# One layer-1 chunk of a DLRM tower kernel in three split passes instead of one f32 matmul

## The diff under test

Chunk 0 of layer 1 is taken out of the plain f32 matmuls. ScalarE copies `z[:, 0, :]` to f32r (`zq_hi`) at step 5, GpSimd subtracts that from `z[:, 0, :]` (`zq_lo`), and TensorE multiplies the halves in three f32r passes at step 16, behind chunks 1 to 3 at steps 7, 9 and 11. GpSimd's subtraction for unit `unit + 2` stands in its program behind the first tree level of the second pair of unit `unit`. VectorE cuts the filter of this chunk into `f0q_hi` and `f0q_lo` once. The first unit's layer 1 stays as it was.

```diff
-AT_LAYER1 = [7, 9, 11, 13, 18]
+AT_LAYER1 = {7: 1, 9: 2, 11: 3, 16: 0, 18: LAST}
+AT_PART, AT_PART_F0 = 5, 6
...
+            def lower_part(unit):
+                pool.wait_ge(zq_hi_done, unit)
+                nc.gpsimd.tensor_tensor(zq_lo[:, :], z[:, 0, :], zq_hi[:, :].bitcast(f32),
+                                        ALU.subtract).then_inc(zq_lo_done, 1)
+
             def add_up(unit, u, pair, staged=None, tiles=2):
...
                     nc.gpsimd.tensor_tensor(t[:, :, 0:half, :], t[:, :, 0:half, :], t[:, :, n - half:n, :],
                                             ALU.add).then_inc(pool_chain, 1)
                     level += 1
+                    if pair == 1 and n == TREES[1][0][0] and unit + 2 < UNITS:
+                        lower_part(unit + 2)
                     pool.wait_ge(pool_chain, unit * LEVELS_PU + level)
...
+
+            lower_part(1)
...
             def layer1(unit, c, first=False):
-                if c == 0 and not first:
+                if c == 1 and not first:
                     pe.wait_ge(z1_added, unit)
                     pe.wait_ge(lo_done, unit)
                     pe.wait_ge(hi_done, unit)
-                if c < LAST:
+                if c == 0 and not first:
+                    pe.wait_ge(f0q_lo_done, 1)
+                    pe.wait_ge(zq_hi_done, unit)
+                    nc.tensor.matmul(cur_ps[:, :], f0q_hi[:, :], zq_hi[:, :], start=False, stop=False)
+                    nc.tensor.matmul(cur_ps[:, :], f0q_lo[:, :], zq_hi[:, :], start=False, stop=False)
+                    pe.wait_ge(zq_lo_done, unit)
+                    nc.tensor.matmul(cur_ps[:, :], f0q_hi[:, :], zq_lo[:, :], start=False, stop=False)
+                elif c < LAST:
                     part = [lo_c <= c < hi_c for lo_c, hi_c in PARTS].index(True)
                     pe.wait_ge(products, unit * NP + part + 1)
-                    nc.tensor.matmul(cur_ps[:, :], f0[:, c, :], z[:, c, :], start=(c == 0), stop=False)
+                    nc.tensor.matmul(cur_ps[:, :], f0[:, c, :], z[:, c, :],
+                                     start=(c == (0 if first else 1)), stop=False)
...
-                            layer1(unit + 1, AT_LAYER1.index(q))
+                            layer1(unit + 1, AT_LAYER1[q])
...
+            def upper_part(unit):
+                act.wait_ge(products, unit * NP + 1)
+                act.wait_ge(cur_done, unit)
+                nc.scalar.copy(zq_hi[:, :], z[:, 0, :]).then_inc(zq_hi_done, 1)
...
+                        if look and q == AT_PART:
+                            upper_part(unit + 1)
...
+                        if unit == 0 and q == AT_PART_F0:
+                            dve.wait_ge(f0_folded, 2)
+                            nc.vector.tensor_copy(f0q_hi[:, :], f0[:, 0, :]).then_inc(f0q_hi_done, 1)
+                        if unit == 0 and q == AT_PART_F0 + 4:
+                            dve.wait_ge(f0q_hi_done, 1)
+                            nc.vector.tensor_tensor(f0q_lo[:, :], f0[:, 0, :], f0q_hi[:, :].bitcast(f32),
+                                                    ALU.subtract).then_inc(f0q_lo_done, 1)
```

More of the change, by code:

```diff
@@ L110, in tower @@
         zp = sb("zp", [P, W], f32r)
+        zq_hi = sb("zq_hi", [P, W], f32r)
+        zq_lo = sb("zq_lo", [P, W], f32r)
+        f0q_hi = sb("f0q_hi", [P, FEATS], f32r)
+        f0q_lo = sb("f0q_lo", [P, FEATS], f32r)
         f1_hi = sb("f1_hi", [P, FIELDS * FEATS], f32r)
@@ L220, in tower @@
         products = sem("products")
+        zq_hi_done = sem("zq_hi_done")
+        zq_lo_done = sem("zq_lo_done")
+        f0q_hi_done = sem("f0q_hi_done")
+        f0q_lo_done = sem("f0q_lo_done")
         hi5_done = sem("hi5_done")
```

## What the kernel has to compute

```python
e = jnp.stack([tbl_0[ids[:, 0]], ..., tbl_31[ids[:, 31]]], axis=1)   # (512, 32, 32)

def _cin_forward(inputs, filters):
    x0 = prev = inputs
    outs = []
    for W in filters:                       # filter_0: 1024 -> 128, filter_1: 4096 -> 128
        z = jnp.einsum('bhd,bmd->bhmd', x0, prev)
        b, h, m, d = z.shape
        z = z.reshape(b, h * m, d)
        cur = jax.nn.relu(jnp.einsum('bpd,pn->bnd', z, W[0]))
        prev = cur
        outs.append(cur)
    return jnp.sum(jnp.concatenate(outs, axis=1), axis=-1)

h = jnp.concatenate([_cin_forward(e, (filter_0, filter_1)), dense_ctx], axis=1)
h = jnp.maximum(h @ W_top1 + b_top1, 0.0)
h = jnp.maximum(h @ W_top2 + b_top2, 0.0)
y = h @ W_top3
```

## Where the time went without the edit

| | |
|---|---|
| time, median of 3 runs | 895.15 us (894.91 to 895.43) |
| the profiled execution | 895.08 us, span 893.3 us |
| granted TensorE clock | 0.998 of full speed |
| PE (TensorE matmul) busy | 863.4 us, 97% of the span |
| VectorE (DVE) busy | 780.1 us, 87% |
| GpSimd (POOL) busy | 691.9 us, 77% |
| ScalarE (ACT) busy | 666.4 us, 75% |
| chain that ended last, by engine | PE 91%, DVE 4%, POOL 2%, others 1% or less |
| the chain, by line | PE y_ps L471, L472, L473 25% each; PE cur_ps L401 13%; PE cur_ps L404 1% |

### One profiled run, no edit

How to read it: one execution, slowest core, us unless ns; L and a number is a source line. 1 busy time by engine, 2 the same in 40 slices (tenths; PEclk the granted TensorE clock), 3 DMA queues, 4 the chain that set the end, 5 groups by cost and what they waited for, 6 DMA issues and landing times.

```text
span 893.3 us, 14038 instructions
## 1 busy us (share of the span) xinstructions
PE 863.4 (97%) x3574; PEld 654.1 (73%) x3574; DVE 780.1 (87%) x2345; ACT 666.4 (75%) x2224; POOL 691.9 (77%) x384
## 2 busy tenths in 40 slices
PE   4699899999999999999999999999999999999998
PEld 2477677777777777777777777777777777777784
DVE  7689988888989888899988888998888988988883
ACT  6477687778787777778787777778777778777783
POOL 6228989997687999999667999998776678666782
PEclk9999999999999999999999999999999999999999
DMA  7312332122222321222222122332211222222000
GB/s 208 115 41 71 81 82 79 49 50 67 76 77 80 81 61 43 69 74 79 77 77 72 44 56 74 80 82 80 77 43 47 66 78 77 78 77 66 12 1 0
DMA packets 49198, 61.42 MB, mean 69 GB/s; under 512 B 11589, under 2 KB 23649, under 8 KB 49122
## 3 DMA queue, kind: packets, MB, share of 16 engines
q1 hardware_dynamic: 45410, 58.66, 23.4%
q0 software_dynamic: 3712, 1.91, 1.5%
HBM read 56.46 MB, written 4.07 MB: 68 GB/s over the span
## 4 chain that ended last, share of the span: by engine, by line
PE 91%; DVE 4%; POOL 2%; issue 1%; DMA 1%; ACT 1%; DVEq 0%
PE y_ps L471 25%; PE y_ps L473 25%; PE y_ps L472 25%; PE cur_ps L401 13%; POOL rows L332 2%; DVE scaled L820 2%; PE cur_ps L404 1%; PE y_ps L514 1%; DMA rows<-tbl,ids_all 1%; DVE z L719 1%; DVE sums L828 0%; PE y_ps L433 0%; PE a_ps L391 0%; DVE wt_dp L696 0%; DVE z L667 0%
## 5 line engine op out<-in xcount | busy, mean ns | idle before, releaser
L634 ACT ACTIVATE scaled<-y_ps,x 128x128 f32<-128x128 f32 x2048 | 586.4, 375 | 168.2 <-PE y_ps L473 164.8
L820 DVE SCALAR_TENSOR_TENSOR scaled<-y_ps,x,scaled 128x128 f32<-128x128 f32 x2048 | 564.9, 344 | 86.1 <-PE y_ps L473 80.3
L358 POOL TENSOR_TENSOR scaled<-scaled 128x2048 f32<-128x2048 f32 (+2 forms) x192 | 530.9, 2765 | 124.0 <-DVE scaled L820 93.1
L471 PE MATMUL y_ps<-f_hi,cur_hi 128*128 128x512 f32 x1024 | 453.0, 442 | 5.2 <-DVE scaled L820 3.5
L473 PE MATMUL y_ps<-f_hi,cur_lo 128*128 128x512 f32 x1024 | 400.5, 391 | 0.0
L472 PE MATMUL y_ps<-f_lo,cur_hi 128*128 128x512 f32 x1024 | 400.2, 391 | 0.0
L471 PEld LDWEIGHTS y_ps<-f_hi,cur_hi 128*128 128x128 f32 x1024 | 192.7, 188 | 74.7 <-DVE scaled L820 34.5
L472 PEld LDWEIGHTS y_ps<-f_lo,cur_hi 128*128 128x128 f32 x1024 | 192.8, 188 | 64.8 <-issue 29.8
L473 PEld LDWEIGHTS y_ps<-f_hi,cur_lo 128*128 128x128 f32 x1024 | 192.5, 188 | 41.4
L401 PE MATMUL cur_ps<-z,f 128*128 128x512 f32 x256 | 131.2, 595 | 1.4 <-DVE z L667 0.7
L332 POOL DMA_INDIRECT rows<-tbl,ids_next x96 | 91.7, 955 | 27.0 <-issue 18.1
(11 more groups left out here) (85 smaller groups left out, 222.0 us busy)
## 6 DMA issues: line engine op xcount, KB each, us to landing
b_rows<-xt_dram SPq DMA_DIRECT2D x248, 128.0 KB, 2.6
a_rows<-xt_dram SPq DMA_DIRECT2D x124, 64.0 KB, 1.9
b_rows<-xt_dram SPq DMA_DIRECT2D x124, 64.0 KB
xt_dram<-xt SPq DMA_DIRECT2D x62, 64.0 KB
rows<-tbl,ids_next POOLq DMA_INDIRECT x96
wt_sb<-wt SPq DMA_DIRECT2D x2, 512.0 KB, 5.3
scaled<-tbl SPq DMA_DIRECT2D x8, 112.0 KB
scaled<-tbl SPq DMA_DIRECT2D x4, 140.0 KB
```

What stands on the lines that cost most here:

```text
L358: nc.gpsimd.tensor_tensor(t[:, :, 0:half, :], t[:, :, 0:half, :], t[:, :, n - half:n, :], ALU.add).then_inc(pool_chain, 1)
L471: nc.tensor.matmul(bank, hi, f1_hi[:, cols], start=True, stop=False)
L634: mul = nc.scalar.mul(scaled[:, (u % 2) * J + j, row + r, :], y_ps[step % YB][:, r, :], x[:, u, j, h:h + 1])
L820: nc.vector.scalar_tensor_tensor(a, y_ps[step % YB][:, r, :], x[:, u, j, h:h + 1], a, ALU.mult, ALU.add).then_inc(macs, 1)
```

## A guess before measuring

TensorE was taken to bound the kernel where the change acts. From 895.15 us, 5.5 saved by the split and 2 x 4 added for waiting on GpSimd gave 897.7 us, with a range of 890 to 903 us.

## Timing with the edit

Change in run time: +0.6%.

| | before | after |
|---|---|---|
| time, median | 895.03 us (894.85 to 895.43) | 900.21 us (899.39 to 901.88) |
| ratio | | 1.006 (95% interval 1.0045 to 1.0075) |
| profiled execution, span | 895.08 us, 893.3 us | 900.19 us, 898.4 us |
| GpSimd busy | 691.9 us, 77% | 733.6 us, 82% |
| TensorE busy | 863.4 us, 97% | 862.0 us, 96% |

A forecast was written before the change was run, and what follows sets the result against it.

The forecast's parts named there:

- three passes for one f32 chunk: TensorE, layer 1: one chunk of 0.86 us becomes three f32r passes of 0.23 us, about 5.5 us saved in 31 units.
- The subtraction was put at 1.33 us: GpSimd's making of the lower half, called the weak point: about 1.33 us, by the row of the same size.
- GpSimd's lateness builds up over the units with gathers: Third tile: GpSimd has no idle time there, so each further 1.33 us makes it later; some 4 us of waiting remain.
- the fifth subtraction: Third tile, after four added subtractions: ready at 610.9, while TensorE wants it near 607.0, or 606.1 after five savings.
- this wait would be all that a tile loses: TensorE at step 16 waits for GpSimd's lower half: some 4 us in the third tile, the second looking the same.
- The term of 8 us for both tiles: Waiting in the second and third tiles, 2 x 4 us, added to the forecast time.
- the first tile, put at nothing: First tile: stages are longer and GpSimd keeps up, so no waiting was added.

## Afterwards

### Why the prediction held in direction and range, and where its sum was short

The forecast was 897.7 us (890 to 903), slower; measured were 900.21 us against 895.03, slower by 5.2 where 2.6 had been reckoned.

- Main cause of the measured outcome: in the stages in which GpSimd also issues gathers, its program with the added subtraction is 27.4 us long, and a stage of the faster TensorE only 25.5. The lateness grows from unit to unit and reaches TensorE in two ways: by the third of the split passes, which waits in TensorE's program for the lower half `zq_lo` that GpSimd makes (4.7 us of idle time in five stages), and by VectorE's running sum of layer 2 (`z2`), which is held while GpSimd runs its long adds. With the subtraction left out the kernel took 889.44 us. With the subtraction and half the gathers TensorE never waited for the lower half and the running sum was never held, and it took 882.41. With all of GpSimd's work kept, but no reader of its lower half and the running sum reading PSUM in place of a second SBUF tile, it took 887.05, where the kernel before with the same running sum took 893.03, so the whole saving came back at full GpSimd load.
- That three passes for one f32 chunk save 0.17 to 0.18 us, 5.5 us in all, was right: an undisturbed stage went from 25.69 to 25.50 us, and without the subtraction the kernel gained 5.8 us. The subtraction was put at 1.33 us and took 1.29.
- That GpSimd's lateness builds up over the units with gathers, to some 4 us at the fifth subtraction, worked out for the third tile and carried over to the second, was right in size: 4.0 us were lost in the second tile, and 4.3 in the third up to that stage. TensorE's idle time before the third pass was 1.9 and 2.9 us of these, and the first 1.5 us of the second tile came by VectorE, so the size that was forecast as one wait is in part luck.
- The step that failed is that this wait would be all that a tile loses (4 us). The third tile lost 7.9: 3.6 of these fell in the next stage, of 29.72 us, in which the running sum took 4.41 us. The forecast had seen GpSimd's lateness only as lateness of its own result, and had not asked what its long adds hold up once they have slid under another VectorE operation. The term of 8 us for both tiles was thus too small by 3.9, and the first tile, put at nothing, lost 0.8 in the same way (running sums of 1.7 and 2.0 us).
- Of the 4.7 us that were lost beyond the forecast the total shows 2.6: the saving was 0.4 larger, and the profiled execution was 1.7 us shorter ahead of the measured stages and behind them. No run shows that these 1.7 us come of the change, so they count as luck too.

How the 4.41 us come about, in the kernel after: VectorE's running sum starts at 621.79, while GpSimd's first add runs from 621.03. The timelines of VectorE and of GpSimd:

```profile
621.79 4.41 DVE L753 SCALAR_TENSOR_TENSOR z<-sums,z 128x512 f32<-128x512 f32 x1
626.13 2.14 DVE L861 SCALAR_TENSOR_TENSOR scaled<-y_ps,x,scaled 128x128 f32<-128x128 f32 x8
```

```profile
621.03 8.75 POOL L373 TENSOR_TENSOR scaled<-scaled 128x2048 f32<-128x2048 f32 x3
```

The first of the three adds takes 4.6 us, so it ends near 625.65, and VectorE's operation 0.55 us behind it, somewhat less than the 0.68 us that it takes when nothing holds it. That is no single case: in four traces (the kernel before, the one after, the one without the subtraction and the one in which nobody reads it) the operation took over 0.8 us 32 times, and each time it ended 0.54 to 0.56 us behind the end of a GpSimd add. GpSimd's add behind that one was slowed a little too, to 2.7 us where 128x1024 elements take 2.4. The same operation with one of its inputs in PSUM took 0.68 to 0.70 us in every stage, with the same adds beside it. The Trainium skill, "SBUF — State Buffer", section "Who interferes with whom", says that "A DVE instruction with two SBUF inputs contends with a GpSimd instruction that reads SBUF"; the traces agree, 4.41 us with two and 0.68 with one. VectorE's multiply-adds of layer 2 (L861), which read one SBUF tile and one bank of PSUM (and a column of `x` as the factor), kept their 343 ns.

What a late VectorE costs does not end with its lateness. TensorE's idle time and clock in stretches of that stage (us, busy time and count by engine, granted clock, DMA share, GB/s):

```profile
620.00:625.00 5.00, 5.00 (x24) 4.14 (x23) 4.98 (x8) 3.84 (x13) 4.92 (x2) 1.00 0.81 217
625.00:627.00 2.00, 0.47 (x3) 0.05 (x1) 2.00 (x5) 0.00 (x0) 1.92 (x2) 1.00 0.00 0
627.00:628.50 1.50, 1.21 (x5) 1.03 (x6) 1.50 (x6) 1.19 (x1) 1.44 (x1) 1.00 0.00 0
628.50:629.50 1.00, 0.58 (x2) 0.02 (x1) 1.00 (x2) 1.00 (x4) 0.99 (x1) 0.59 0.03 8
629.50:630.50 1.00, 0.91 (x1) 0.50 (x2) 1.00 (x5) 1.00 (x5) 0.87 (x2) 0.50 0.00 0
630.50:631.50 1.00, 1.00 (x3) 0.40 (x2) 1.00 (x1) 1.00 (x5) 1.00 (x2) 0.50 0.00 0
631.50:632.50 1.00, 1.00 (x5) 0.82 (x4) 1.00 (x5) 1.00 (x5) 1.00 (x1) 0.71 0.00 0
```

TensorE was idle for most of 625 to 627 us, waiting for banks that VectorE had not emptied. Soon behind 628.5 its granted clock fell to 0.5, the lower of its two levels (1.2 GHz), until about 632 us, and meanwhile it waited once more, for VectorE's product. The f32 chunk behind that wait took 2.05 us, and the next one, at a clock of 1.00 again, 1.02 (TensorE's timeline):

```profile
629.59 2.05 PE L427 MATMUL cur_ps<-z,f 128*128 128x512 f32 x2 [0.51 <-DVE z L701]
633.13 1.02 PE L427 MATMUL cur_ps<-z,f 128*128 128x512 f32 x2
```

The last gather, which was late as well, is not what made this stage long, by an estimate: with no reader and the running sum on PSUM, ScalarE's copy of `x` began 3.2 us after the last gather did (614.75 to 617.92). In the kernel after, whose last gather began at 620.06, that gives 623.3 us, and ScalarE had other work until 624.1.

What stays open: the share of each way in the 12.7 us cannot be given as two numbers that add up. With one way closed the other takes over part of the loss: with the running sum on PSUM the waits for the lower half grew from 4.7 to 5.4 us, and with no reader of the lower half the running sums grew to 3.4 us in three stages, of 27.4 to 27.5 us.

### What to carry to other kernels

Work that is handed to a helper engine must fit into that engine's fullest stage and not its average one: GpSimd was 77% busy over the span, yet in the units with gathers it soon had little idle time but the 0.3 us between two gathers, and 1.3 us more there cost more than TensorE saved in all stages. When an engine falls late, ask not only who waits for its result but also what its long instructions will now run beside; a VectorE operation with two SBUF inputs next to GpSimd's adds is such a place. A wait that is taken away alone proves little in such a case, as the next one carries the same lateness, so close them together before the cause is called found.

### What the runs showed of the hardware that was not expected

- One VectorE operation of 0.68 us took up to 4.41 us beside a GpSimd add of 4.6 us, and 0.68 to 0.70 us throughout with one input in PSUM; each of the 32 held operations ended 0.54 to 0.56 us behind the end of an add. Before the change it already took 1.2 to 2.1 us in seven stages, and reading PSUM alone gave 2.2 us back (895.27 to 893.03 us).
- In a stage in which TensorE stood nearly idle from 625 to 627 us, its granted clock was at 0.5 from soon behind 628.5 to about 632 us, and one f32 chunk took 2.05 us there instead of 1.02. The clock fell to 0.5 in one more place, in both kernels: at the wait of 3.5 us in the stage to unit 3 (from 100.9 to 104.2 us before, from 99.7 to 103.0 after).
